# A gated first stage in another order, with the first key pair's weight residual on VectorE

## Chip, cores and metric

The kernel runs on the 8 cores of one Trainium2 chip as one launch. Each core computes 128 of the 1024 rows of the output (a quarter of the batch, half of its 256 tokens), with no exchange between cores. The metric is the device time of the slowest core in microseconds.

## What is computed

`x` is (4, 256, 256), the context is (4, 256, 256), all float32. First comes a gated cross-attention with 16 heads of 16, then two cross-attention layers with 16 heads of 128 over the same context, each with one further key and value (`bias_k`, `bias_v`), then an MLP:

```python
a = layer_norm(ctx) * gamma + beta
Q, K, V = x @ Wq.T, a @ Wk.T, a @ Wv.T                 # 16 heads of 16
x = x + tanh(gate) * (softmax(Q K / 4, masked) @ V) @ Wo.T
for layer in (1, 2):                                    # 16 heads of 128
    q = layer_norm(x) @ wq + bq
    k, v = ctx @ wk + bk, ctx @ wv + bv                 # and bias_k, bias_v as key 257
    x = x + softmax(q k / sqrt(128)) v @ wo + bo
x = x + gelu(layer_norm(x) @ w_fc1 + b_fc1) @ w_fc2 + b_fc2
```

## The kernel before

The five engines' programs are written out by hand, each in its own block of `build_program`, and meet at semaphores (`wait_ge`, `then_inc`). SyncE issues every load.

Matmuls of the context's projections, the scores and the outputs run as three passes (`three_passes`, L265) over operands that are split into a high part (names in H) and a residual (names in L). For the weights `wv` and `wk`, ScalarE makes the high part and GpSimd the residual (`splits_hi`, L710; `splits_lo`, L1076), half a block of four heads at a time, in the order of the tables `ACT_HI` and `POOL_LO`.

A projection of the context is a *fill*: `(V, n, tt)` gives the values of four heads for 128 tokens, `(K, p)` the keys of two heads. Fills are put between the steps of the attention so that TensorE has work while the other engines go through a softmax: `GATED_FILL` names those of the gated stage's steps k, `END_FILL` those at a layer's end, `STEP_FILL` those of the 16 steps p of the two layers. The fills and some other products use three PSUM banks in turn (`ring`); a bank is taken only when its former user has been read (`take_bank`, L388; `released`, L271).

The gated stage starts with a warm-up of ten idle products on TensorE (`keep_warm`), the transposes of the context and of x, the context's norm, Q0, and the first half of its keys (`gated_keys(0)`). The gated values (`gated_rows`, into `a_ps`) come next, then in steps k = 0 to 9 the scores of two heads (`gated_scores`), on VectorE their maxima with the mask (`gated_maxima`), on ScalarE the exponentials, on VectorE the division (`normalise`), on TensorE the transposes of the weights, the fill, the values. VectorE splits the masked queries (`mask_queries`: q0mL), the gated keys (`gated_keys_lo`: k0L) and the context (ctxL); GpSimd prepares the mask (L1100 to L1104) and the difference of the values' biases, `beta_s`, which goes to DRAM and comes back spread over the partitions (`load_beta`).

A step p of the layers gives scores, transposes, a fill, queries, output and values of two heads. The output weights `wo` come in halves into one buffer: `load_wo` waits until both parts of the former half are made (VectorE's `split_wo_hi`, GpSimd's `split_wo_lo`), and VectorE waits for its landing two steps later. SyncE issues in a fixed list, whose later part is sorted by the step in which a buffer comes free (L372 to L380), so a load that waits holds back those behind it.

Ahead of the MLP the last norm is scaled, transposed into `pt_ps` and given its affine (`hT`); idle products stand before and behind the transposes (L664, L666).

Of the kernel before, what the change touches and what calls it, by code (L numbers as in the profile page):

```python
# [16 lines left out]
ACT = mybir.ActivationFunctionType  # L17
F32 = mybir.dt.float32
# [29 lines left out]
QUADS = LAYERS * HEADS // QUAD  # L48
LQ = HEADS // QUAD
# [7 lines left out]
WARM_UP = 10  # L57
VSLOTS = 4
PT_SLOTS = 4
# [23 lines left out]
GATED_FILL = {1: [(V, 0, 0)], 2: [(V, 0, 1)], 3: [(K, 0)], 4: [(K, 1)], 5: [(V, 1, 0)], 6: [(V, 1, 1)], 7: [(K, 2)],  # L83
              8: [(K, 3)], 9: [(V, 2, 0)]}
END_FILL = [
    {"transposes": [], "values": [(V, 2, 1)], "output": [(V, 3, 0), (V, 3, 1)], "norm": [(K, 4)], "queries": [(K, 5)]},
# [4 lines left out]
    0: [(K, 6)], 1: [(K, 7)], 2: [(K, 8)], 3: [], 4: [(K, 9)], 5: [(V, 4, 0)], 6: [(V, 4, 1)], 7: [(V, 5, 0)],  # L91
# [1112 lines left out]
```

## Time and profile before

| what | us |
|---|---|
| median of five runs | 166.38 |
| lowest and highest of the five | 152.49, 168.15 |
| the profiled execution, its own time | 152.94 |
| its span on the slowest core (core 5) | 151.2 |
| spans of the eight cores | 147.3 to 151.2 |
| busy on core 5: TensorE, VectorE, ScalarE, GpSimd | 141.1, 102.3, 101.8, 73.8 |

The profile is of one execution, read on its slowest core; times in it count from the first instruction of that core, and what lies around the span is 1.7 us. A row of the timeline gives the start, the time that the instruction or merged instructions took, the engine (SPq is SyncE's queue), the line, the output and inputs, and in brackets the idle time before it with what ended it. Matmuls are pipelined, so their own times overlap; the distance between two starts tells what a group of them costs.

### The profile page before, as it was taken

The page shows a single profiled execution, that of the slowest core. Times are in us where ns is not written, and L with a number is a line of the kernel's source. Part 1 is how long each engine was busy: PE and PEld are TensorE (multiplying, and loading weights), DVE is VectorE, ACT ScalarE, POOL GpSimd, SP SyncE. Part 2 cuts the span into 40 slices and gives each one's busy share as a digit, 9 for nine tenths or more (in the row PEclk, how much of TensorE's full clock was granted, in tenths as well). Part 3 has the DMA queues.
Part 4 walks back from the last instruction along what each step waited for, and adds up shares of the span by engine and source line. Part 5 has one row for each costly group of instructions (what it writes and reads, how often), then busy time and mean ns, then how long its engine had stood idle before and what let it go on. Part 6 is the DMA issues. An engine that isn't in the chain of part 4 may idle for free.

```text
span 151.2 us, 3307 instructions; the slowest of 8 cores (147.3 to 151.2 us)
## 1 busy us (share of the span) xinstructions
PE 141.1 (93%) x1094; PEld 127.7 (84%) x1094; DVE 102.3 (68%) x325; ACT 101.8 (67%) x276; POOL 73.8 (49%) x81
## 2 busy tenths in 40 slices
PE   7886999999999999999899999999997699999992
PEld 7663678787789999999699899999996699979992
DVE  0654768768575699683988847469799487843471
ACT  3734957997686698797767675658876375636540
POOL 3086573895360098476959900009699454300000
PEclk9999999999999999999999999999999999999999
DMA  5989995899784469889869983039699222000001
GB/s 147 202 281 259 167 254 198 198 229 243 223 249 182 144 207 63 305 202 244 264 191 178 291 176 47 0 122 263 153 75 218 81 69 69 4 0 0 4 0 35
DMA packets 8689, 23.58 MB, mean 156 GB/s; under 512 B 1104, under 2 KB 1488, under 8 KB 8416
## 3 DMA queue, kind: packets, MB, share of 16 engines
q1 hardware_dynamic: 8672, 23.36, 61.1%
q8 instruction: 9, 0.15, 0.4%
q14 instruction: 8, 0.07, 0.2%
HBM read 23.21 MB, written 0.15 MB: 155 GB/s over the span
## 4 chain that ended last, share of the span: by engine, by line
PE 49%; DMA 13%; DVE 12%; ACT 9%; issue 8%; POOL 6%; SPq 2%; ACTq 0%; DVEq 0%
DMA wo_raw<-wo 10%; PE ring L267 6%; PE ring L269 6%; PE ring L268 6%; PE ring L431 6%; PE a_ps L593 5%; ACT pr L726 5%; PE pt_ps L502 4%; DVE pr L878 4%; DMA bv_s<-bv_rows 3%; DVE s L953 2%; PE ring L675 2%; PE sc L445 2%; PE o_ps L269 2%; PE o_ps L267 2%
## 5 line engine op out<-in xcount | busy, mean ns | idle before, releaser
L1089 POOL TENSOR_TENSOR woL<-wo_raw,woH 128x512 fp32r<-128x512 f32 x15 | 19.2, 1283 | 31.9 <-DVE woH L918 31.9
L1081 POOL TENSOR_TENSOR wkL<-wk_raw,wkH 128x512 fp32r<-128x512 f32 x16 | 20.6, 1309 | 7.4 <-ACT wkH L717 7.2
L1081 POOL TENSOR_TENSOR wvL<-wv_raw,wvH 128x512 fp32r<-128x512 f32 x15 | 19.5, 1312 | 8.3 <-ACT wvH L717 8.3
L878 DVE TENSOR_SCALAR_CACHE_REDUCE pr<-pr,rs 128x256 f32<-128x256 f32 x48 | 21.1, 477 | 0.8
L267 PE MATMUL ring<-ctxH,wkH 128*128 128x256 f32 x64 | 19.0, 297 | 0.0
L431 PE MATMUL ring<-hT,wq_raw 128*128 128x128 f32 x128 | 17.0, 276 | 1.6 <-issue 1.6
L734 ACT ACTIVATE pt<-pt_ps 128x512 f32<-128x512 f32 x24 | 14.2, 593 | 5.7 <-PE pt_ps L502 5.6
L268 PE MATMUL ring<-ctxL,wkH 128*128 128x256 f32 x64 | 17.8, 279 | 0.0
L269 PE MATMUL ring<-ctxH,wkL 128*128 128x256 f32 x64 | 17.8, 279 | 0.0
L431 PEld LDWEIGHTS ring<-hT,wq_raw 128*128 128x128 f32 x128 | 15.7, 191 | 2.0 <-issue 1.8
L726 ACT ACTIVATE pr<-sc,nb 128x257 f32<-128x257 f32 x32 | 14.9, 475 | 3.4 <-DVE nb L871 3.0
L502 PE MATMUL pt_ps<-ident,pr 128*128 128x128 f32 x96 | 15.2, 281 | 2.0 <-DVE pr L878 1.6
L894 DVE SCALAR_TENSOR_TENSOR kL<-ring,kH 128x512 fp32r<-128x512 f32 x16 | 11.0, 689 | 7.5 <-ACT kH L741 7.5
L593 PE MATMUL a_ps<-pt,v 128*128 128x128 f32 x120 | 16.0, 276 | 0.0
L761 ACT ACTIVATE aH<-a_ps,prm 128x128 fp32r<-128x128 f32 x30 | 9.4, 365 | 9.7 <-PE a_ps L593 9.7
L502 PEld LDWEIGHTS pt_ps<-ident,pr 128*128 128x128 f32 x96 | 10.6, 141 | 5.5 <-DVE pr L878 4.8
L593 PEld LDWEIGHTS a_ps<-pt,v 128*128 128x128 f32 x120 | 14.7, 191 | 0.3 <-issue 0.2
L267 PE MATMUL ring<-wvH,ctxH 128*128 128x512 f32 x32 | 13.8, 432 | 0.0
L269 PE MATMUL ring<-wvH,ctxL 128*128 128x512 f32 x32 | 12.7, 395 | 0.0
L268 PE MATMUL ring<-wvL,ctxH 128*128 128x512 f32 x32 | 12.6, 395 | 0.0
L751 ACT ACTIVATE qH<-ring,prm 128x128 fp32r<-128x128 f32 x32 | 10.0, 366 | 3.9 <-PE ring L431 3.7
L911 DVE SCALAR_TENSOR_TENSOR aL<-a_ps,prm,aH 128x128 fp32r<-128x128 f32 x30 | 9.1, 344 | 4.9 <-ACT aH L761 4.9
(129 smaller groups left out, 373.7 us busy)
## 6 DMA issues: line engine op xcount, KB each, us to landing
wv_raw<-wv SPq DMA_DIRECT2D x8, 512.0 KB, 7.2
wk_raw<-wk SPq DMA_DIRECT2D x8, 512.0 KB, 6.7
wq_raw<-wq SPq DMA_DIRECT2D x8, 512.0 KB, 7.6
wo_raw<-wo SPq DMA_DIRECT2D x16, 256.0 KB, 5.8
beta<-beta_rows SPq DMA_DIRECT2D x8, 256.0 KB, 7.8
w_s<-w SPq DMA_DIRECT2D x2, 1024.0 KB, 9.6
w0o_s<-w0o SPq DMA_DIRECT2D x1, 512.0 KB, 6.4
rows_b<-out_rows SPq DMA_DIRECT2D x1, 384.0 KB, 7.2
```

The source lines that it names most:

```text
L267: pe.matmul(dst, lhs[0], rhs[0], start=first, stop=False)
L268: pe.matmul(dst, lhs[0], rhs[1], start=False, stop=False)
L269: return pe.matmul(dst, lhs[1], rhs[0], start=False, stop=last)
L431: mm = pe.matmul(dst[:, h * P:(h + 1) * P], wq_raw[:, n % 2, c:c + HD], hT[:, kt, :], start=kt == 0, stop=kt == KT - 1)
L502: mm = pe.transpose(pt_ps[:, c:c + P], pr[:, s % 2, h, tt * P:(tt + 1) * P], ident[:, :])
L593: mm = pe.matmul(heads_bank(p, h), v[:, n % VSLOTS, tt, hh * HD:(hh + 1) * HD], pt[:, (G0 + p) % PT_SLOTS, (h * TT + tt) * P:(h * TT + tt ...
L726: e = act.activation(pr[:, s % 2, h, 0:width], src[:, h, 0:width], ACT.Exp, bias=nb[:, s % 2, h:h + 1], scale=scale, accum_out=sm[:, s % 2 ...
L734: act.activation(pt[:, s % PT_SLOTS, :], pt_ps[:, :], ACT.Copy).then_inc(pt_cp, 1)
L878: t = dve.tensor_scalar(pr[:, s % 2, h, 0:SEQ], pr[:, s % 2, h, 0:SEQ], rs[:, s % 2, h:h + 1], None, ALU.mult, ALU.add, accum_out=told[:, ...
L894: dve.scalar_tensor_tensor(kL[:, n % VSLOTS, hh:hh + 2, 0:SEQ], ring_bank((K, p))[:, :].rearrange("p (h t) -> p h t", h=2), SCALE, as_f32( ...
L1081: pool.tensor_tensor(half(flat(lo[:, n % WSLOTS]), h), half(raw[:, n % 2, :], h), as_f32(half(flat(hi[:, n % WSLOTS]), h)), ALU.subtract). ...
L1089: pool.tensor_tensor(half(flat(woL[:, n % 2]), h), half(wo_raw[:, :], h), as_f32(half(flat(woH[:, n % 2]), h)), ALU.subtract).then_inc(wo_ ...
```

## The change

1. The gated stage. The warm-up has five products; two more stand between the transposes of x and those of the normed context. The gated values come in two halves (`gated_rows(tt)`), with `gated_scores(0)` between them, and the second half of the gated keys follows. The fills of the stage start with the keys: K0 in step 0, K1 in step 1, then V00 and so on, ten fills instead of nine. ScalarE makes ctxH behind k0H instead of ahead of the affine, and takes the first exponentials ahead of its loop. VectorE makes q0mL in two halves with k0L between them, and ctxL behind them.
2. The weights of keys are split by pairs of heads (`weight_half`), and for the first two blocks they are loaded by pairs too. One table, `SPLITS`, gives the order for both engines. The residual of the first pair is made by VectorE behind the first maxima; GpSimd makes that of the second.
3. SyncE loads x and the parameters ahead of w0q; ScalarE's queue loads the biases (in 32 pieces of 128, for 8 of 512 before) and the mask; wk(0) is loaded ahead of the wait for `beta_done`, wv(0) behind it. `beta_s` is written to DRAM in eight copies, and each sixteen partitions read one of them. The mask takes two passes instead of three.
4. Five slots for keys instead of four, and the fills of the later steps move with it: K8 and K9 in steps 0 and 1, V31 in step 2, none in steps 3 and 4.
5. The last norm is scaled and transposed in two halves, into two banks; two idle products instead of four stand behind it.

```diff
-WARM_UP = 10
+WARM_UP = 5
+KSLOTS = 5
-GATED_FILL = {1: [(V, 0, 0)], 2: [(V, 0, 1)], 3: [(K, 0)], 4: [(K, 1)], 5: [(V, 1, 0)], 6: [(V, 1, 1)], 7: [(K, 2)],
-              8: [(K, 3)], 9: [(V, 2, 0)]}
+GATED_FILL = {0: [(K, 0)], 1: [(K, 1)], 2: [(V, 0, 0)], 3: [(V, 0, 1)], 4: [(K, 2)], 5: [(K, 3)], 6: [(V, 1, 0)],
+              7: [(V, 1, 1)], 8: [(K, 4)], 9: [(K, 5)]}
-    0: [(K, 6)], 1: [(K, 7)], 2: [(K, 8)], 3: [], 4: [(K, 9)], 5: [(V, 4, 0)], 6: [(V, 4, 1)], 7: [(V, 5, 0)],
+    0: [(K, 8)], 1: [(K, 9)], 2: [(V, 3, 1)], 3: [], 4: [], 5: [(V, 4, 0)], 6: [(V, 4, 1)], 7: [(V, 5, 0)],
-ACT_HI = {-12: [(V, 0, 0), (V, 0, 1)], -10: [(K, 0, 0), (K, 0, 1)], -9: [(V, 1, 0)], -8: [(V, 1, 1)],
...
-POOL_LO = {-12: [(V, 0, 1)], -10: [(K, 0, 0), (K, 0, 1)], -9: [(V, 1, 0)],
...
+SPLITS = {-12: [(K, 0, 0), (K, 0, 1)], -11: [(V, 0, 0), (V, 0, 1)], -10: [(K, 1, 0)], -9: [(K, 1, 1)],
...
...
+            def load_wk_pair(n, h):
+                sp.dma_start(weight_half(K, quad_view(wk_raw[:, n, :]), h),
+                             weight_half(K, quad_view(wk[n]), h)).then_inc(d_wk_pair[n][h], 16)
...
             sp.dma_start(flat(c_rows[:, :, :]), ctx_rows).then_inc(d_crows, 16)
-            sp.dma_start(flat(w0q_s[:, :, :]), w0q).then_inc(d_w0q, 16)
             sp.dma_start(x[:, :], x_rows).then_inc(d_x, 16)
             sp.dma_start(prm[:, :], cols).then_inc(d_prm, 16)
+            sp.dma_start(flat(w0q_s[:, :, :]), w0q).then_inc(d_w0q, 16)
             sp.dma_start(flat(w0k_s[:, :, :]), w0k).then_inc(d_w0k, 16)
-            sp.dma_start(mask8[:, :], mask_rows).then_inc(d_mask, 16)
-            sp.dma_start(flat(bv_s[:, :, :]), bv_rows).then_inc(d_bv, 16)
             sp.dma_start(flat(w0v_s[:, :, :]), w0v).then_inc(d_w0v, 16)
+            load_wk_pair(0, 0)
+            load_wk_pair(0, 1)
+            sp.wait_ge(beta_done, 1)
+            sp.dma_start(bass.AP(tensor=beta_rows.tensor, offset=beta_rows.offset, ap=[
+                [BW, BPARTS], [QUADS * QW, BCOPIES], [1, BW]]),
+                beta_s[:, :].unsqueeze(1).to_broadcast([BPARTS, BCOPIES, BW])).then_inc(d_rows_out, 16)
             load_wv(0)
-            load_wk(0)
-            sp.wait_ge(beta_done, 1)
-            sp.dma_start(beta_rows, beta_s[:, :]).then_inc(d_rows_out, 16)
+            load_beta(0)
+            load_wk_pair(1, 0)
+            load_wk_pair(1, 1)
             load_wv(1)
             sp.dma_start(flat(w0o_s[:, :, :]), w0o).then_inc(d_w0o, 16)
-            load_beta(0)
-            load_wk(1)
             load_beta(1)
...
             mm.then_inc(x_tr, 1)
+            keep_warm(2)
...
             gated_keys(0)
-            gated_rows()
+            gated_rows(0)
+            gated_scores(0)
+            gated_rows(1)
+            gated_keys(1)
+            pe.wait_ge(c_lo, 1)
             for k in range(G0 + 2):
                 if k >= 2:
                     transposes(k - 2)
                 if k == 1:
-                    gated_keys(1)
                     gated_scores(k)
-                    pe.wait_ge(c_lo, 1)
                 fill(GATED_FILL.get(k, []))
-                if k < G0 and k != 1:
+                if 1 < k < G0:
                     gated_scores(k)
...
             keep_warm(9)
-            norm_transposes(NORMS - 1)
-            keep_warm(4)
+            for kt in range(KT):
+                pe.wait_ge(ln_xn, TT + NORMS - 1 + kt)
+                pe.transpose((pt_ps, a_ps)[kt][:, 0:P], xn[:, kt * P:(kt + 1) * P], ident[:, :]).then_inc(ln_tr, 1)
+            keep_warm(2)
...
             load_table(ACT.Sqrt, 0)
+            for i in range(2):
+                act.dma_start(bv_s[:, i, :], bass.AP(tensor=bv_rows.tensor, offset=bv_rows.offset + i * QW, ap=[
+                    [2 * QW, QUADS], [BW, QW // BW], [1, BW]])).then_inc(d_bv, 16)
+            act.dma_start(mask8[:, :], mask_rows).then_inc(d_mask, 16)
...
-            act.wait_ge(c_tr, 1)
-            act.activation(flat(ctxH[:, :, :]), o_ps[:, :], ACT.Copy).then_inc(c_hi, 1)
             norm_affine(0, 0, anT[:, 0, :], context_bank(0)[:, 0:SEQ])
...
             gated_keys_hi(0)
+            act.wait_ge(c_tr, 1)
+            act.activation(flat(ctxH[:, :, :]), o_ps[:, :], ACT.Copy).then_inc(c_hi, 1)
+            splits_hi(GATED_AT - 1)
...
+            mask_queries(0)
+            gated_keys_lo(0)
+            mask_queries(1)
             dve.wait_ge(c_hi, 1)
             dve.tensor_tensor(flat(ctxL[:, :, :]), o_ps[:, :], as_f32(flat(ctxH[:, :, :])),
                               ALU.subtract).then_inc(c_lo, 1)
-            mask_queries()
-            gated_keys_lo(0)
-
-            dve.wait_ge(wv_hi[0], 1)
-            dve.tensor_tensor(half(flat(wvL[:, 0]), 0), half(wv_raw[:, 0, :], 0), as_f32(half(flat(wvH[:, 0]), 0)),
-                              ALU.subtract).then_inc(wv_lo[0], 1)
             dve.wait_ge(mask_ready, 1)
             gated_maxima(0)
+            dve.wait_ge(wk_hi[0], 1)
+            dve.tensor_tensor(weight_half(K, wkL[:, 0], 0), weight_half(K, quad_view(wk_raw[:, 0, :]), 0),
+                              as_f32(weight_half(K, wkH[:, 0], 0)), ALU.subtract).then_inc(wk_lo[0], 1)
             gated_values_copy()
...
-            pool.tensor_copy(maskb[:, :], mask8[:, :]).then_inc(mask_s, 1)
+            pool.tensor_scalar(maskb[:, :], mask8[:, :], -1.0, 3.0e38, ALU.add, ALU.mult).then_inc(mask_s, 1)
             pool.wait_ge(mask_s, 1)
-            pool.tensor_scalar(maskb[:, :], maskb[:, :], 1.0, 3.0e38, ALU.subtract, ALU.mult).then_inc(mask_s, 1)
-            pool.wait_ge(mask_s, 2)
-            pool.tensor_scalar(maskb[:, :], maskb[:, :], 10.0, None, ALU.mult).then_inc(mask_ready, 1)
+            pool.tensor_scalar(maskb[:, :], maskb[:, :], 10.0, 1.0, ALU.mult, ALU.mult).then_inc(mask_ready, 1)
```

TensorE in the gated stage, before, from the gated values (`a_ps`) on; `sc` takes the scores, `ring2` the gated keys, `ring0` the first fill, which is V00 here (`wvH`):

```order
L491 MATMUL a_ps<-w0v_s,anT 128x256 x4
L517 MATMUL sc<-k0H,q0mH 128x256 x2
L517 MATMUL sc<-k0L,q0mH 128x256 x2
L517 MATMUL sc<-k0H,q0mL 128x256 x2
L482 MATMUL ring2<-anT,w0k_s 128x256 x2
L517 MATMUL sc<-k0H,q0mH 128x256 x2
L517 MATMUL sc<-k0L,q0mH 128x256 x2
L517 MATMUL sc<-k0H,q0mL 128x256 x2
L267 MATMUL ring0<-wvH,ctxH 128x512
L268 MATMUL ring0<-wvL,ctxH 128x512
L269 MATMUL ring0<-wvH,ctxL 128x512
```

In the change, from the first half of the gated keys on:

```order
L495 MATMUL ring2<-anT,w0k_s 128x256 x2
L502 MATMUL a_ps<-w0v_s,anT 128x256 x2
L527 MATMUL sc<-k0H,q0mH 128x256 x2
L527 MATMUL sc<-k0L,q0mH 128x256 x2
L527 MATMUL sc<-k0H,q0mL 128x256 x2
L502 MATMUL a_ps<-w0v_s,anT 128x256 x2
L495 MATMUL ring2<-anT,w0k_s 128x256 x2
L264 MATMUL ring0<-ctxH,wkH 128x256
L265 MATMUL ring0<-ctxL,wkH 128x256
```

The scores stand between two halves of the gated values, the second half of the keys has moved ahead of the second scores, and the first fill is K0 (`wkH`), which comes ahead of the second scores.

VectorE from the affine of the normed context to the first maxima (the four rows on `s0` and `nb`), before:

```order
L966 TENSOR_SCALAR anT<-pt_ps,prm 128x256
L969 TENSOR_TENSOR ctxL<-o_ps,ctxH 128x512
L933 SCALAR_TENSOR_TENSOR q0mL<-ring0,prm,q0mH 128x256 x2
L938 TENSOR_TENSOR k0L<-ring2,k0H 128x256
L975 TENSOR_TENSOR wvL<-wv_raw,wvH 128x512
L953 ISA s0,nb<-sc,maskb 128x256
L953 ISA nb 128x1
L953 ISA s0,nb<-sc,maskb 128x256
L953 ISA nb 128x1
```

In the change:

```order
L991 TENSOR_SCALAR anT<-pt_ps,prm 128x256
L955 SCALAR_TENSOR_TENSOR q0mL<-ring0,prm,q0mH 128x256
L960 TENSOR_TENSOR k0L<-ring2,k0H 128x256
L955 SCALAR_TENSOR_TENSOR q0mL<-ring0,prm,q0mH 128x256
L997 TENSOR_TENSOR ctxL<-o_ps,ctxH 128x512
L975 ISA s0,nb<-sc,maskb 128x256
L975 ISA nb 128x1
L975 ISA s0,nb<-sc,maskb 128x256
L975 ISA nb 128x1
L1002 TENSOR_TENSOR wkL<-wk_raw,wkH 128x2x256
```

The context's residual ctxL has moved behind those of the queries and keys; the residual of wv ahead of the maxima is gone, and one of wk stands behind them.

VectorE from the first division (`rs`, then `pr`) to the second, before:

```order
L875 RECIPROCAL rs<-sm 128x2
L878 TENSOR_SCALAR pr,told<-pr,rs 128x256 x2
L938 TENSOR_TENSOR k0L<-ring2,k0H 128x256
L875 RECIPROCAL rs<-sm 128x2
L878 TENSOR_SCALAR pr,told<-pr,rs 128x256 x2
```

In the change:

```order
L900 RECIPROCAL rs<-sm 128x2
L903 TENSOR_SCALAR pr,told<-pr,rs 128x256 x2
L919 SCALAR_TENSOR_TENSOR kL<-ring0,kH 128x2x256
L960 TENSOR_TENSOR k0L<-ring2,k0H 128x256
L900 RECIPROCAL rs<-sm 128x2
L903 TENSOR_SCALAR pr,told<-pr,rs 128x256 x2
```

The residual of K0's keys (`kL`) stands ahead of that of the gated stage's second half of keys (`k0L`, read from `ring2`).

## Rows read from the trace of the kernel before

**Rows 1.** Windows of core 5: stretch, its length, each engine's busy time, PEclk, DMA.

```profile
10.00:15.00 5.00, 3.62 (x22) 2.55 (x23) 2.08 (x8) 1.54 (x4) 3.62 (x6) 1.00 0.88 269
...
20.00:60.00 40.00, 39.85 (x341) 34.59 (x340) 29.67 (x100) 32.41 (x85) 22.63 (x26) 1.00 0.75 199
...
60.00:80.00 20.00, 19.32 (x156) 18.57 (x155) 15.03 (x49) 15.54 (x47) 13.72 (x15) 1.00 0.84 235
...
110.00:120.00 10.00, 7.86 (x66) 7.28 (x65) 7.79 (x25) 6.52 (x21) 7.64 (x7) 1.00 0.79 135
```

**Rows 2.** Cores: span and mean granted clock of a core whose windows have no holes.

```profile
core 2: 147.3 us, clock 1.000
```

**Rows 3.** Chain of waits, core 5, first stage: start us, us, what.

```profile
3.51 4.55 DMA bv_s<-bv_rows
...
8.13 1.26 POOL beta_s L1097
...
9.82 1.09 POOL maskb L1102
...
13.92 0.42 DVE s L953
...
14.75 0.63 PE sc L517 x5
...
16.29 0.90 DVE pr L878 x4
```

**Rows 4.** Timeline of core 5, 6 to 22 us: start us, us, engine, instruction.

```profile
6.58 0.58 ACT L776 ACTIVATE ctxH<-o_ps 128x512 fp32r<-128x512 f32 x1
...
7.62 0.68 DVE L969 TENSOR_TENSOR ctxL<-o_ps,ctxH 128x512 fp32r<-128x512 f32 x1
...
9.18 0.38 ACT L698 ACTIVATE k0H<-ring 128x256 fp32r<-128x256 f32 x1
...
9.19 0.88 DVE L933 SCALAR_TENSOR_TENSOR q0mL<-ring,prm,q0mH 128x256 fp32r<-128x256 f32 x2 [0.89 <-ACT q0mH L780]
...
9.76 1.99 PE L491 MATMUL a_ps<-w0v_s,anT 128*128 128x256 f32 x8 [0.62 <-DMA w0v_s<-w0v]
...
9.98 0.41 DVE L938 TENSOR_TENSOR k0L<-ring,k0H 128x256 fp32r<-128x256 f32 x1
...
13.31 0.69 DVE L975 TENSOR_TENSOR wvL<-wv_raw,wvH 128x512 fp32r<-128x512 f32 x1 [2.92 <-ACT wvH L717]
...
19.23 0.39 PE L517 MATMUL sc<-k0H,q0mH 32*128 32x256 f32 x2
...
20.20 0.36 PE L267 MATMUL ring<-ctxH,wkH 128*128 128x256 f32 x1
...
21.79 0.39 PE L517 MATMUL sc<-k0H,q0mH 32*128 32x256 f32 x2
```

**Rows 5.** Groups of instructions and of loads (size, us to landing), core 5.

```profile
L1081 POOL TENSOR_TENSOR wkL<-wk_raw,wkH 128x512 fp32r<-128x512 f32 x16 | 20.6, 1309 | 7.4 <-ACT wkH L717 7.2
...
L894 DVE SCALAR_TENSOR_TENSOR kL<-ring,kH 128x512 fp32r<-128x512 f32 x16 | 11.0, 689 | 7.5 <-ACT kH L741 7.5
...
wo_raw<-wo SPq DMA_DIRECT2D x16, 256.0 KB, 5.8
...
w0v_s<-w0v SPq DMA_DIRECT2D x1, 256.0 KB, 5.7
```

**Rows 6.** Timeline of core 2, SyncE and VectorE, around a load of output weights.

```profile
66.94 0.33 SPq L339 DMA_DIRECT2D wo_raw<-wo  x1
...
73.73 0.49 DVE L918 CAST woH<-wo_raw 128x512 fp32r<-128x512 f32 x1
```

**Rows 7.** Timeline of core 5 ahead of the last layer's matmuls.

```profile
140.95 1.06 PE L445 MATMUL sc<-zero 128*128 128x128 f32 x8
...
141.15 0.73 DVE L1048 TENSOR_SCALAR hT<-pt_ps,prm 128x128 f32<-128x128 f32 x2 [0.54 <-PE pt_ps L398]
```

**Rows 8.** Windows of core 7, columns as in group 1.

```profile
15.00:20.00 5.00, 5.00 (x19) 3.90 (x18) 3.20 (x16) 3.60 (x13) 2.52 (x2) 0.50 0.83 144
```

More of the change, by code:

```diff
@@ L223, in build_program @@
         d_bv, d_rows_out = sem("d_bv"), sem("d_rows_out")
+        d_wk_pair = [[sem(f"d_wk{n}_pair{h}") for h in range(2)] for n in range(2)]
         d_wo = [sem(f"d_wo{h}") for h in range(2)]
@@ L484, in gated_keys, with gated_rows @@
                 mm.then_inc(k0_mm, 1)
-            def gated_rows():
-                dst = a_ps
+            def gated_rows(tt):
                 pe.wait_ge(d_w0v, 16)
-                for tt in range(TT):
-                    for kt in range(KT):
-                        mm = pe.matmul(dst[:, tt * HID:(tt + 1) * HID], anT[:, kt, tt * P:(tt + 1) * P],
-                                       w0v_s[:, kt, :], start=kt == 0, stop=kt == KT - 1)
+                for kt in range(KT):
+                    mm = pe.matmul(a_ps[:, tt * HID:(tt + 1) * HID], anT[:, kt, tt * P:(tt + 1) * P],
+                                   w0v_s[:, kt, :], start=kt == 0, stop=kt == KT - 1)
                 mm.then_inc(v0_mm, 1)
@@ L849, in _, with norm_stats @@
         def _(dve):
-            def norm(i, srcs, dsts, done):
+            def norm_stats(srcs, done):
                 for t, src in enumerate(srcs):
-                    if i == 0:
-                        dve.wait_ge(d_crows, 16)
                     dve.bn_stats(ln_st[:, t, :], src).then_inc(ln_stat, 1)
@@ L960, in _ @@
             dve.memset(eps[:, :], EPS).then_inc(consts, 1)
-            norm(0, [c_rows[:, t, :] for t in range(TT)], [c_n[:, t, :] for t in range(TT)], 0)
+            dve.wait_ge(d_crows, 16)
+            norm_stats([c_rows[:, t, :] for t in range(TT)], 0)
+            norm_root(0, TT)
+            norm_scale(0, [c_rows[:, t, :] for t in range(TT)], [c_n[:, t, :] for t in range(TT)])
             dve.wait_ge(x_tr, 1)
@@ L1042, in _ @@
             dve.wait_ge(o_mm, LAYERS * LP)
[L1043 to L1045 removed]
+            norm_stats([o_ps[:, 0:HID]], TT + LAYERS)
+            norm_root(NORMS - 1, 1)
+            dve.wait_ge(ln_rs, NORMS)
+            for kt in range(KT):
+                c = slice(kt * P, (kt + 1) * P)
+                dve.tensor_scalar(xn[:, c], o_ps[:, c], ln_mv[:, 0, 0:1], ln_rstd[:, 0:1],
+                                  ALU.subtract, ALU.mult).then_inc(ln_xn, 1)
             c = C_LN + (NORMS - 1) * 2 * KT
             for kt in range(KT):
[L1048 removed]
+                dve.wait_ge(ln_tr, NORMS + kt)
+                dve.tensor_scalar(hT[:, kt, :], (pt_ps, a_ps)[kt][:, 0:P],
                                   prm[:, c + kt:c + kt + 1], prm[:, c + KT + kt:c + KT + kt + 1],
@@ L1076, in splits_lo @@
             def splits_lo(step):
-                for kind, n, h in POOL_LO.get(step, []):
+                for kind, n, h in SPLITS.get(step, []):
                     raw, hi, lo, ready, done = {
@@ L1116, in _ @@
                     pool.wait_ge(kb_lo, 1)
-                    for n in range(VSLOTS):
+                    for n in range(KSLOTS):
                         key_bias(n)
```

121 lines of the change are left out of this document (66 added, 55 removed).

## Prediction

> **What bounds the kernel now.** I read the windows of the slowest core first [rows 1]. From 20 to 60 us TensorE is busy for 39.85 of 40 us: there its own work sets the time, and whatever it has already done when it enters that stretch comes off the end. Before 20 us it has gaps (3.62 busy of 5 between 10 and 15), and later two holes: 0.68 between 60 and 80, 2.14 between 110 and 120. Core 2, with the same code, has neither of the holes, and its span is 147.3 [rows 2] against 151.2. So there are two stocks to win from: the gaps of the first stage, which every core has, and the holes, 2.82 us on the core that ends last.
>
> Then the chain of waits [rows 3]. In the first stage it hangs on a small load: bv_s lands at 8.06 (3.51 + 4.55), GpSimd subtracts for 1.26, makes the mask in three passes (one shown: 1.09), and VectorE takes the first maxima only at 13.92, behind a split of wv (0.69, from 13.31) [rows 4]. TensorE's second scores come at 14.75. Last, the timeline [rows 4] for what each step of the new order costs.
>
> **The change part by part.**
>
> *The first stage.* I follow it to the fourth gated scores, scores(3). Before, the third scores start at 19.23 and the fourth at 21.79, with three fills (V00, V01, K0) behind them; in the change four fills (K0, K1, V00, V01) stand ahead of scores(3). A fill is worth 1.59 (20.20 to 21.79) [rows 4], so the mark to beat is 21.79 + 1.59 = 23.38.
>
> First, when VectorE can take the first maxima. On ScalarE the 0.58 of ctxH leaves the place ahead of the affine and goes behind k0H; I take 0.5 of it, so k0H, which ended at 9.18 + 0.38 = 9.56, ends near 9.05. Behind it VectorE has k0L 0.41, the second q0mL 0.44 (half of 0.88) and ctxL 0.68 [rows 4]: 10.6. The mask must be there by then. If bv_s lands no earlier than before, at 8.06, GpSimd needs a quarter of 1.26 (128 columns instead of 512) and two passes at 1.09: 10.55, just in time; its load now stands first on ScalarE's queue, so I cost it at nothing. If that cover is gone, each us that it lands later costs one.
>
> Second, when TensorE can give the scores. The new order puts the first half of the gated rows ahead of scores(0), and these rows waited for w0v_s until 9.76 [rows 4], 5.7 after its issue [rows 5]. The two loads taken from SyncE's list ahead of it let it be issued about 0.95 sooner, but the bytes ahead of it stay the same. Its landing is not shown for the new order: at the latest 9.76, at the earliest 8.8; I take the middle, 9.25. From there half of the rows (1.0 of 1.99), scores(0) 0.63 [rows 3], the other half 1.0 and the second half of the keys, about 1.0 as well: K0 can start at 12.85. On VectorE the maxima begin at 10.9, take 0.83 (13.92 to 14.75 [rows 3]), then comes the residual of the first key pair, 0.69 by the wv row of the same size [rows 4]: 12.45. So TensorE's row sets K0, at t = 12.85 (12.4 to 13.35 over the bounds). On GpSimd the residual takes 1.31 [rows 5], which would end at 13.05: moving it to VectorE is worth only 0.2 here, because w0v_s is nearly as late.
>
> Third, from t to scores(3). K0 1.59, scores(1) 0.63, the maxima 0.83: t + 3.1. Then VectorE normalises (0.90 [rows 3] and a short reciprocal, 1.1 together), splits the keys of K0 (0.69 [rows 5]) and of the gated stage (0.41 [rows 4]): t + 5.3. The last of these frees ring2, the bank that V00 writes, so V00 starts there and not earlier. TensorE's own work up to that point is K0, scores, K1 and a set of transposes, 1.59 + 1.59 + 0.97 (scores and transposes, 19.23 to 20.20) = 4.15: a new wait of 1.2 us, in two pieces. V00 puts scores(2) at t + 6.95, and the stretch from there to scores(3) is the old one with one fill in it, 21.79 - 19.23 = 2.56: t + 9.5 = 22.35. That is 1.03 ahead of the mark: **-1.0** (-0.5 to -1.5). Of the old gap, the 13.92 that becomes 10.9, two thirds is given back by this new wait and by w0v_s.
>
> *SyncE's list.* wv, beta, the second wk pair and w0o now stand behind the wait for beta's subtraction. Nothing that is needed before V00 stands there but wv(0), which V00 needs at 18; wk(0) and wv(0) have merely changed places. I cost it at nothing; the cover is gone if wv(0) lands later than some 14, as ScalarE and GpSimd take some 4 us over its two halves. The wk pairs and the eightfold write of beta change the shape of the transfers and hardly their sum.
>
> *The steps of the first layer.* V31 and K9 move forward, so two steps in a row (3 and 4) have no fill. The output weights have one buffer of two halves: the load issued at 66.94 was needed at 73.73, 6.8 later [rows 6]. A step without its fill is up to 1.59 shorter, which leaves 5.2 to 5.4 against 5.8 to landing [rows 5]: **+0.3** to 0.4 on VectorE; 0 where the load is quick, 1.4 where it is slow. I take 0.3. The fifth slot for keys lets K8 and K9 be made sooner and costs nothing on a path.
>
> *The end.* The last norm goes in two halves, and four idle products become two: half of 1.06 for the eight matmuls of the four [rows 7] is 0.5, if the affine (0.73 for two halves) keeps pace, which ends one half, 0.36, sooner: **-0.4** (-0.3 to -0.5).
>
> *The sum* is made against the profiled execution, 152.94: 152.94 - 1.0 - 0.4 + 0.3 = 151.84, by the bounds 150.9 to 153.5. It is near the lowest of the five runs (152.49) and not near their median (166.38); I predict for executions like the profiled one. I round to **151.8**.
>
> **The rivals.**
>
> *The holes close (150 and below).* The end is set by the core with the worst holes. Wk's load and K4's splits leave step 0, which lets the output weights' loads start sooner, and the cores leave the first stage more alike: core 7 ran at half clock from 15 to 20 (0.50 [rows 8]), behind a wait like the 1.38 us that core 5 stood idle between 10 and 15, and that wait is gone. For it speaks that core 2 has no hole; against it that the second layer's list of loads, where 2.14 of the 2.82 lies, is not touched. Without the holes the time is 151.8 - 2.8 = 149.0, 2.6% faster.
>
> *A cold array (slower).* The warm-up falls from ten products to five, and the array waits between its few transposes until Q0. Core 7 shows that a stretch with gaps costs half the clock: 0.50 between 15 and 20, at 1.2 GHz [rows 8]. The mechanism decides if the granted clock is still half when Q0 starts. Then Q0 and the keys' two halves (3.0) and the rows and scores (2.6) take twice as long, 5.6 more, of which the wait for w0v_s hides about one: 151.8 + 4.6 = 156.4, 2.3% slower; if the clock comes back by the first keys, 153.8. Against it: two products are added between the transposes of x and those of the context.
>
> The Trainium skill (TensorE: Matmul & The Clock Gate, section "What's actually happening") has the array start at half rate and get every pulse only once it has been kept busy; the trace agrees on core 7, where the clock fell behind a gap. By that rule alone a shorter warm-up speaks against this change, and the time would be the one of this rival.
>
> *The holes grow.* With steps 3 and 4 short, the slow core's load of output weights costs 1.4 and not 0.3, and w0v_s lands at 9.76: 151.8 + 1.1 + 0.5 = 153.4.
>
> **How the numbers follow.** The forecast 0.55 (its own range 150.6 to 153.2), the holes close 0.23, the holes grow 0.15, the cold array 0.07. The predicted time is 151.8. The range reaches into the closing holes and past the growing ones: 148.4 to 154.4; what is left out is the lower half of the first rival and the cold array. About 2% (3.06 us) is what a measurement of this kernel tells from no change. Faster by more than that means under 149.9: most of the first rival and the edge of the forecast, 0.24. Slower means over 156.0: half of the cold array and a little of the growing holes, 0.06. Within 2%: 0.70.
>
> **What would show it.** Right: the first maxima near 10.9; K0's first matmul near 12.85 and V00's 5.3 behind it, with waits on VectorE of 1.2 in all ahead of it; scores(3) near 22.35; core 2 at about 146. The terms are wrong if w0v_s lands outside 8.8 to 9.8, if GpSimd's mask and not the scores ends the wait of the first maxima, or if V00 waits for its own weights. The prediction is wrong if the clock at Q0 is half, or if the hole between 110 and 120 on the slowest core is under 0.5 or over 3.

## The result, and the profile after

| | changed kernel | kernel before | ratio, 95% interval |
| --- | --- | --- | --- |
| first measurement, median | 170.69 us (6 runs, 169.36 to 173.51) | 160.71 us (10 runs, 152.34 to 168.15) | 1.118 [1.101, 1.135] |
| second measurement | 157.29 and 157.68 us | 152.68 to 153.62 us | 1.028 [1.024, 1.032] |

In all 14 executions on record of the first measurement one or two pairs of neighbouring cores ran at a granted clock of about 0.81 (as in some executions of the kernel before), so that 1.118 doesn't measure the change; the second row, and the ratios below, compare executions in which no pair does so and neither die lags the other, and only undisturbed cores are compared. The change makes the kernel 2.8% slower. The forecast was 151.8 us, no difference of 2%.

Spans and clocks of three cores of the profiled execution:

```profile
core 0: 146.7 us, clock 1.000
...
core 2: 165.7 us, clock 0.821
...
core 7: 153.9 us, clock 0.978
```

Cores 2 and 3 are the pair at 0.81 in this execution. Of the other six, core 0 shows what was forecast, and core 7, the longest, what sets the time where no pair is at 0.81. Core 0, timeline (start us, us, engine, line), to be held against [rows 4]:

```profile
6.70 0.34 SPq L373 DMA_DIRECT2D beta_rows<-beta_s  x1
...
11.08 0.42 DVE L975 CUSTOM_DVE_ANT_0 s<-sc,maskb 128x256 f32<-128x256 f32 x1
...
11.72 0.72 SPq L337 DMA_DIRECT2D beta<-beta_rows  x1
12.49 1.22 SPq L328 DMA_DIRECT2D wk_raw<-wk  x2
...
12.61 0.36 PE L264 MATMUL ring<-ctxH,wkH 128*128 128x256 f32 x1
...
17.57 0.50 PE L264 MATMUL ring<-wvH,ctxH 128*128 128x512 f32 x1 [0.27 <-DVE k0L L960]
17.59 0.63 ACT L736 ACTIVATE wkH<-wk_raw 128x512 fp32r<-128x512 f32 x1 [2.64 <-DMA wk_raw<-wk]
...
18.13 0.50 ACT L746 ACTIVATE pr<-s,nb 128x256 f32<-128x256 f32 x1
...
19.24 0.17 DVE L900 RECIPROCAL rs<-sm 128x2 f32<-128x2 f32 x1 [1.72 <-ACT pr L746]
...
20.38 0.65 PE L513 MATMUL pt_ps<-ident,pr 128*128 128x128 f32 x4 [0.60 <-DVE pr L903]
...
22.38 0.38 PE L527 MATMUL sc<-k0H,q0mH 32*128 32x256 f32 x2
```

First maxima at 11.08 (forecast 10.9), K0 at 12.61 (12.85), V00 at 17.57 (18.15), scores(3) at 22.38 (22.35). But the line at 17.59 was in no step of the forecast: ScalarE stood 2.64 us for weights of the second block of keys, the first pair of the two in that block (K2; the expectations below call the whole block the second key pair). SyncE issued both pairs at 12.49 only, behind the load of beta at 11.72, which waits until beta, whose write was issued at 6.70, is in DRAM. The exponentials of step 1 stood behind ScalarE's wait. On core 0 that costs TensorE 0.60. Core 7, where ScalarE had these weights five us later:

```profile
12.65 1.21 SPq L328 DMA_DIRECT2D wk_raw<-wk  x2
...
22.51 0.63 ACT L736 ACTIVATE wkH<-wk_raw 128x512 fp32r<-128x512 f32 x1 [6.95 <-DMA wk_raw<-wk]
...
24.16 0.17 DVE L900 RECIPROCAL rs<-sm 128x2 f32<-128x2 f32 x1 [5.93 <-ACT pr L746]
...
25.30 1.12 PE L513 MATMUL pt_ps<-ident,pr 128*128 128x128 f32 x4 [4.80 <-DVE pr L903]
```

The reader follows one wait through three engines: 6.95 on ScalarE, 5.93 on VectorE, 4.80 on TensorE. And then the four transposes take 1.12 instead of 0.65: the clock has fallen. Windows of core 7, columns as in [rows 1]; the first stretch answers [rows 1], whose core had 3.62 there, the second has a mean of 0.66 granted, that is TensorE went between 2.4 and 1.2 GHz:

```profile
10.00:15.00 5.00, 4.84 (x32) 3.88 (x32) 3.72 (x10) 4.52 (x14) 1.94 (x4) 1.00 0.56 149
20.00:30.00 10.00, 5.20 (x30) 3.74 (x33) 3.44 (x16) 5.19 (x14) 5.33 (x13) 0.66 0.77 259
...
80.00:100.00 20.00, 19.74 (x145) 18.31 (x144) 14.48 (x43) 13.12 (x35) 12.00 (x11) 1.00 0.66 211
```

So the gap of the first stage is closed (1.38 us idle of 5 in [rows 1]), and a wider one, a wait of 4.80 with half clock behind it, stands ten us later.

The load itself was not later than before. The kernel before, core 5, issues it at the same time, and its ScalarE comes to the copy only at 25.76, without a wait:

```profile
12.76 0.43 SPq L319 DMA_DIRECT2D wk_raw<-wk  x1
...
25.76 1.16 ACT L717 ACTIVATE wkH<-wk_raw 128x512 fp32r<-128x512 f32 x2
```

### The profile page after: what moved, and what is told of

Read it like the earlier page. It is cut to its first block, busy times and chain, and to the rows that moved or that the text cites. A ratio compares the mean times of both kernels' runs of the same rounds, so it can differ in the third digit from the quotient of the medians.

```text
span 167.1 us, 3290 instructions; the slowest of 8 cores (146.7 to 167.1 us)
## 1 busy us (share of the span) xinstructions
PE 159.2 (95%) x1084; PEld 147.1 (88%) x1084; DVE 104.7 (63%) x326; ACT 102.6 (61%) x276; POOL 71.3 (43%) x80
## 4 chain that ended last, share of the span: by engine, by line
PE 84%; DMA 10%; ACT 2%; DVE 1%; issue 1%; SPq 0%; POOL 0%; ACTq 0%; DVEq 0%
PE ring L443 10%; PE a_ps L605 10%; PE ring L264 10%; PE ring L265 9%; PE ring L266 9%; PE pt_ps L513 8%; DMA wk_raw<-wk 5%; DMA bv_s<-bv_rows 3%; PE o_ps L266 3%; PE o_ps L265 3%; PE o_ps L264 3%; PE ring L689 3%; PE sc L264 3%; PE sc L265 3%; PE sc L266 3%; DMA beta_rows<-beta_s 2%
## 5 line engine op out<-in xcount | busy, mean ns | idle before, releaser
L1113 POOL TENSOR_TENSOR wkL<-wk_raw,wkH 128x512 fp32r<-128x512 f32 x14 | 17.9, 1292 | 13.2 <-ACT wkH L736 13.2
L264 PE MATMUL ring<-ctxH,wkH 128*128 128x256 f32 x64 | 20.9, 327 | 0.0
L443 PE MATMUL ring<-hT,wq_raw 128*128 128x128 f32 x128 | 19.8, 307 | 0.0
L513 PE MATMUL pt_ps<-ident,pr 128*128 128x128 f32 x96 | 17.4, 313 | 2.5 <-DVE pr L903 2.5
L443 PEld LDWEIGHTS ring<-hT,wq_raw 128*128 128x128 f32 x128 | 18.7, 223 | 0.3
L605 PE MATMUL a_ps<-pt,v 128*128 128x128 f32 x120 | 18.6, 308 | 0.0
L605 PEld LDWEIGHTS a_ps<-pt,v 128*128 128x128 f32 x120 | 17.4, 222 | 0.2 <-issue 0.2
L513 PEld LDWEIGHTS pt_ps<-ident,pr 128*128 128x128 f32 x96 | 12.6, 156 | 4.4 <-DVE pr L903 3.3
L264 PEld LDWEIGHTS ring<-ctxH,wkH 128*128 128x128 f32 x64 | 14.1, 220 | 0.3
L265 PEld LDWEIGHTS ring<-ctxL,wkH 128*128 128x128 f32 x64 | 14.1, 220 | 0.1
```

The source lines that it names most:

```text
L264: pe.matmul(dst, lhs[0], rhs[0], start=first, stop=False)
L265: pe.matmul(dst, lhs[0], rhs[1], start=False, stop=False)
L443: mm = pe.matmul(dst[:, h * P:(h + 1) * P], wq_raw[:, n % 2, c:c + HD], hT[:, kt, :], start=kt == 0, stop=kt == KT - 1)
L513: mm = pe.transpose(pt_ps[:, c:c + P], pr[:, s % 2, h, tt * P:(tt + 1) * P], ident[:, :])
L605: mm = pe.matmul(heads_bank(p, h), v[:, n % VSLOTS, tt, hh * HD:(hh + 1) * HD], pt[:, (G0 + p) % PT_SLOTS, (h * TT + tt) * P:(h * TT + tt ...
L1113: pool.tensor_tensor(weight_half(kind, lo[:, n % WSLOTS], h), weight_half(kind, quad_view(raw[:, n % 2, :]), h), as_f32(weight_half(kind, ...
```

## The experiments

**The changed kernel again.**

> The changed kernel itself once more, beside the others of this call on one chip. Theory 'the late weights also bring the throttle' (the kernels whose second key pair lands late show a pair of cores at a granted clock of 0.81 in most executions: 27 of 31 so far with the variants, against 10 of 23 of the kernel before): at least 8 of 10 executions have such a pair here too, and an execution without one takes 155 to 158 us. Rival 'it is the chip and chance': about half of the executions have one, as in the kernel before on the same chip.

Measured: 157.29 and 157.68 us, ratio 1.028 [1.024, 1.032], and 157.85 in a third execution without a pair at 0.81, which the ratio leaves out: slower, as expected of such executions. A pair at 0.81 showed in 3 of 6 executions: the rival (chip and chance) is the nearer one, and no later reading rests on that clock.

**The weights early.** The loads of the second block of key weights go ahead of the load that waits for beta.

```diff
             load_wv(0)
-            load_beta(0)
             load_wk_pair(1, 0)
             load_wk_pair(1, 1)
+            load_beta(0)
```

> The loads of the second key pair (wk 1, both halves) stand ahead of the beta(0) load in SyncE's list instead of behind it; nothing else differs from the changed kernel. Theory 'late weights': they are issued from about 8 us instead of 12.5 and land at about 13 to 14.5 us, ScalarE's copy of them finds them there, transposes(1) begins at about 20.0 us on every core instead of 20.4 to 22.8, no TensorE idle of over 1 us stands before scores(3), the granted clock holds 1.0 from 20 to 30 us, and the cores at granted clock 1.0 take 145.5 to 148 us where those of the changed kernel take 146.5 to 156. Rival 'the DMA queues are full anyway': they land at 17 us or later as before and the spans do not move. Neither says anything of the cores at a granted clock of 0.81: theory 'hole first, throttle after' would have these go too (all cores under 151 us, about 149 us in all), rival 'early dense stretch' keeps at least one pair of cores at 0.81 in each execution, 163 to 172 us.

Measured: 151.87 to 153.18 us, ratio 0.997 [0.994, 1.001]. All eight cores of the profile show clock 1.000; spans 146.5 to 151.4. Core 7 of this kernel:

```profile
8.51 1.31 SPq L328 DMA_DIRECT2D wk_raw<-wk  x2
...
15.79 0.62 ACT L736 ACTIVATE wkH<-wk_raw 128x512 fp32r<-128x512 f32 x1
...
20.37 0.66 PE L513 MATMUL pt_ps<-ident,pr 128*128 128x128 f32 x4
...
22.36 0.38 PE L527 MATMUL sc<-k0H,q0mH 32*128 32x256 f32 x2
```

Issued 4.1 us earlier, the weights wait for ScalarE instead of ScalarE for them, TensorE's idle of 4.80 is gone, and scores(3) start at 22.36, on the core that was the worst of the undisturbed ones. Two lines moved take back all that the change had cost (1.028 to 0.997). The spans of the best cores hardly moved, as only the worst ones had paid, and pairs at 0.81 did not go (6 of 10 executions): "hole first, throttle after" is refuted.

**The same hole, cured on ScalarE.** The loads stay late; the copy moves a step down.

```diff
-SPLITS = {-12: [(K, 0, 0), (K, 0, 1)], -11: [(V, 0, 0), (V, 0, 1)], -10: [(K, 1, 0)], -9: [(K, 1, 1)],
+SPLITS = {-12: [(K, 0, 0), (K, 0, 1)], -11: [(V, 0, 0), (V, 0, 1)], -9: [(K, 1, 0), (K, 1, 1)],
```

> ScalarE's copy of the first half of the second key pair's weights goes one step down ScalarE's order, behind the exponentials of step 1; the loads stay as late as in the changed kernel. Theory 'ScalarE's order': what makes the hole is that the exponentials stand behind a copy whose data are not there, so transposes(1) comes at about 20 us as where the weights are early, and the hole at 20 to 23 us goes; but the copy then waits in step 2 in front of the exponentials(2) and of the copy out of the transposes, so on the cores where the weights land at 21 to 22 us about 1 to 2 us of the wait are left: undisturbed spans 146.5 to 152, mean 149 to 150, against 150.9 of the changed kernel. Rival 'it is the landing itself, and TensorE wants the weights': the spans stay at a mean of 150.5 to 151.5.

Measured: 153.34 to 154.66 us, ratio 1.006 [1.001, 1.010], undisturbed spans 146.1 to 152.9, mean 148.8 to 149.5. On core 6 ScalarE stands for the weights until 22.61, as late as on the worst core above, but the transposes come at 20.25:

```profile
20.25 0.66 PE L513 MATMUL pt_ps<-ident,pr 128*128 128x128 f32 x4
...
22.61 1.34 ACT L736 ACTIVATE wkH<-wk_raw 128x512 fp32r<-128x512 f32 x2 [3.64 <-DMA wk_raw<-wk]
```

So it is ScalarE's order that made the hole: a landing as late does no harm to these transposes when the copy stands behind the exponentials. The rest of the wait went where it was expected. Core 6, waits of TensorE and of ScalarE (us in total, times, longest):

```profile
PE a_ps L542 <- ACT pt L754: 2.7, 1, 2.7
```

```profile
ACT wkH L736 <- DMA wk_raw<-wk: 3.6, 1, 3.6
```

**The residual on GpSimd**, the part named in the title, first in the changed kernel, then with the early loads (there also those of the second value weights):

```diff
-            dve.wait_ge(wk_hi[0], 1)
-            dve.tensor_tensor(weight_half(K, wkL[:, 0], 0), weight_half(K, quad_view(wk_raw[:, 0, :]), 0),
-                              as_f32(weight_half(K, wkH[:, 0], 0)), ALU.subtract).then_inc(wk_lo[0], 1)
...
+            pool.wait_ge(wk_hi[0], 1)
+            pool.tensor_tensor(weight_half(K, wkL[:, 0], 0), weight_half(K, quad_view(wk_raw[:, 0, :]), 0),
+                               as_f32(weight_half(K, wkH[:, 0], 0)), ALU.subtract).then_inc(wk_lo[0], 1)
             pool.wait_ge(wk_hi[0], 2)
-            pool.wait_ge(wk_lo[0], 1)
```

> The residual of the first key pair's weights goes back from VectorE to GpSimd; the rest of the changed kernel stays. Theory 'this part is small': GpSimd needs about 1.3 us for it where VectorE needs about 0.7, K0 starts 0 to 1 us later than 12.6 us, and spans at granted clock 1.0 move by -0.3 to +1.0 us. Rival 'it is VectorE's new work that makes the holes': V00 and the second maxima come 0.7 us earlier and the spans of undisturbed cores fall by 0.5 us or more. On the cores at a granted clock of 0.81: theory 'early dense stretch' says unchanged (a pair in each execution, 163 to 172 us).

> The two early loads, and the residual of the first key pair's weights on GpSimd instead of VectorE, that is without the part of the change that stands in its name. Theory 'this part is worth a few tenths': one residual takes 1.3 us on GpSimd where VectorE takes 0.7, K0 starts 0.2 to 1.2 us later than with VectorE, the copy of V00's operands 0.7 us earlier; the sum is -0.3 to +0.7 us on the spans, 151.5 to 153.5 us in all, no difference by 2%. Rival 'it carries the early start': K0 is 1.5 us or more later and the time 153.5 to 154.5.

Measured: 156.49 us for the first (157.45 in another execution without a pair at 0.81), against 157.29, 157.68 and 157.85 of the changed kernel, which were measured on another chip; 151.02 to 153.17 us for the second, ratio 0.997 [0.993, 1.001], where the same loads with VectorE's residual gave 0.996 [0.990, 1.002] (below). The first comparison is weak, as it hangs on single executions; neither shows a difference. Core 1 of the second says why:

```profile
11.14 1.28 POOL L1138 TENSOR_TENSOR wkL<-wk_raw,wkH 128x512 fp32r<-128x512 f32 x1 [0.86 <-ACT wkH L736]
11.43 0.42 DVE L975 CUSTOM_DVE_ANT_0 s<-sc,maskb 128x256 f32<-128x256 f32 x1
...
12.85 0.47 PE L264 MATMUL ring<-ctxH,wkH 128*128 128x256 f32 x1
```

GpSimd ends at 12.42, before TensorE is through with the rows and keys; K0 comes 1.42 behind the first maxima, with VectorE 1.53 behind (11.08 to 12.61 above).

**Warm-up and a later start.** Ten warm-up products; and TensorE waiting for `wv_lo` ahead of its first fill.

> Ten warm-up products at the start instead of five. Theory 'short warm-up': the granted clock stays 1.0 through 8 to 12 us on the cores that fell to 0.5 there (two of the six undisturbed ones in the profile), each of these gains 0.5 to 1.0 us at the first matmuls, and the others pay 0 to 0.5 us. Rival 'the gaps between the loads set it': the same number of cores falls to 0.5 before 12 us. Theory 'early dense stretch': a pair at 0.81 in each execution still.

> TensorE waits for the residuals of the first value weights before its first filling projection, so that the run of projections begins at about 16 to 18 us instead of 12.6; the work is the same. Theory 'early dense stretch' (a pair of cores falls to a granted clock of 0.81 because the projections begin at 12.6 us, close behind the first products and at one moment on all cores): the pairs at 0.81 go from every execution to about half of them, as in the kernel before, and the undisturbed cores take 3 to 5 us more (150 to 158 us). Rival 'it is the load of the whole program, whenever it begins': a pair stays at 0.81 in each execution, from the later start on, and the time is 168 to 176 us.

Measured: 158.17 us in the one undisturbed execution with ten products; in its profile no undisturbed core was at half clock before 12 us, but neither was one of the kernel with the early key loads and five products. So it is inconclusive whether five products made the cold start of cores 1 and 5 (below). The later start: 158.69 us undisturbed, spans 152.2 to 156.9, a wait of 3.8 us on TensorE and a granted clock of 0.50 behind it on all eight cores; a pair at 0.81, or two, in 4 of 5 executions. That speaks against "early dense stretch", which expected one in about half of them; five executions don't settle it.

**The value weights early too**, as the loads above, and `load_wv(1)` also ahead of `load_beta(0)`.

> The loads of the second key pair and of the second value weights both stand ahead of the beta(0) load. Theory 'everything behind the beta wait is late': the wk load that landed at 30.6 us on the slowest core and w0o come 0.5 to 1 us earlier, PE's loss of 0.3 to 0.6 us in each of 20 to 30 and 30 to 40 us on that core goes, and the slowest core gains about 0.5 us; the beta rows land later (about 20 us) and no wait for them is seen. Rival 'the beta rows are what is late': VectorE's first value sum waits for beta, a new hole of 0.5 to 2 us opens between 18 and 24 us, and the cores take 147.5 to 153 us.

Measured: 151.86 to 153.79 us, ratio 0.996 [0.990, 1.002]; slowest core of the profile 150.2 instead of 151.4. There is no wait for the first beta, as the theory said; VectorE waits 0.6 to 1.7 us for a later one, near 48 us, on six cores. Within the noise of the kernel before and of the other. What is left sits where the steps have no fill; here core 4, its window and the copy of `wo` that VectorE waits for in it:

```profile
80.00:100.00 20.00, 17.98 (x136) 16.72 (x135) 12.80 (x33) 11.38 (x27) 5.90 (x7) 1.00 0.44 148
```

```profile
81.65 0.43 DVE L943 CAST woH<-wo_raw 128x512 fp32r<-128x512 f32 x1 [2.47 <-DMA wo_raw<-wo]
```

**Three attempts on that hole.** V31 from step 2 to step 4 (with the key loads alone early); VectorE's normalisation ahead of its copy of wo; four large loads later (these two with both loads early).

```diff
-    0: [(K, 8)], 1: [(K, 9)], 2: [(V, 3, 1)], 3: [], 4: [], 5: [(V, 4, 0)], 6: [(V, 4, 1)], 7: [(V, 5, 0)],
+    0: [(K, 8)], 1: [(K, 9)], 2: [], 3: [], 4: [(V, 3, 1)], 5: [(V, 4, 0)], 6: [(V, 4, 1)], 7: [(V, 5, 0)],
```

```diff
-                        split_wo_hi(p // 2, p % 2)
                         normalise(G0 + p)
+                        split_wo_hi(p // 2, p % 2)
```

```diff
-                later += [(done_at[V, n - 2], load_wv, n), (BETA_AT[n], load_beta, n),
-                          (done_at[K, n - 2], load_wk, n), (2 * (n - 2) - 1, load_wq, n)]
+                later += [(done_at[V, n - 2] + (2.5 if n >= 6 else 0), load_wv, n), (BETA_AT[n], load_beta, n),
+                          (done_at[K, n - 2] + (2.5 if n >= 7 else 0), load_wk, n), (2 * (n - 2) - 1, load_wq, n)]
...
-            later += [(5, load_w2), (7, load_w1), (-4.5, load_rows)]
+            later += [(6.8, load_w2), (7, load_w1), (-4.5, load_rows)]
```

> The second key pair's loads ahead of the beta(0) load, and the projection V30-31 second half moved from step 2 to step 4, which had none. Theory 'the empty steps 3 and 4': the waits of up to 1.5 us for the probabilities at the transposes between 76 and 90 us (VectorE stands behind a wo load there, on three of eight cores) go, those cores fall from 149.7 to 151.4 to about 148.5 to 149.5, and the slowest core sets 150.5 to 152 us of time against 152 to 153 with the loads alone. Rival 'the hole only moves': step 3 or the steps behind show the same 1 to 1.5 us, and the time stays at 152 to 153 us.

> The two early loads (second key pair and second value weights ahead of the beta(0) load), and in each step of the layers VectorE normalises the probabilities ahead of its copy of the next half of wo, not behind it. Theory 'VectorE stands behind the wo load': the waits of 0.6 to 1.5 us of TensorE for the probabilities between 80 and 100 us, on three to four of eight cores, fall under 0.4 us, busy time there goes from 18.0 to 18.9 up to 19.7 us, spans are 146.5 to 149 on every core, and the time is 150.0 to 151.0 us, ratio to the kernel before 0.98 to 0.985. Rival 'the wait moves on': VectorE still stands at the wo load, now ahead of the value sums and of the next maxima, TensorE waits as long one item later, and the time stays at 151.5 to 153.5 us.

> The two early loads; besides, in the first layer SyncE issues the loads of the value weights 6 and 7, of the last key weights and of w2 (1 MB) two to three steps later, behind the halves of wo that VectorE waits for there. Theory 'the wo half shares the DMA engines': the halves issued at 73.5 and 77.5 us land in 3 to 4.5 us instead of up to 6 to 8, the waits of 1.0 to 1.5 us of TensorE for the probabilities at 80 to 90 us fall under 0.5 us on every core, and the time is 150.0 to 151.5 us, ratio to the kernel before 0.98 to 0.99. Rival 'the later loads are late themselves': ScalarE waits for the value weights 6 at step 6 or for the keys 7 at step 8, a hole of over 1 us opens behind 88 us, and the time is 152 to 156 us.

Measured: 157.49 and 159.79 us, ratio 1.035 [1.027, 1.044]; 157.94 to 158.02, ratio 1.034 [1.028, 1.040]; 152.57 to 154.46, ratio 0.997 [0.993, 1.002]. The first two are as slow as the change itself, and again an engine that works in order stands at a load with work behind it that TensorE wants at once. Core 3 of the first (its profiled execution took 160.08 us), TensorE, VectorE and two issues of SyncE:

```profile
PE pt_ps L513 <- DVE pr L903: 4.9, 1, 4.9
```

```profile
DVE woH L943 <- DMA wo_raw<-wo: 5.9, 1, 5.9
```

```profile
74.02 0.59 SPq L337 DMA_DIRECT2D beta<-beta_rows  x1
...
75.32 0.37 SPq L349 DMA_DIRECT2D wo_raw<-wo  x1
```

Core 5 of the second:

```profile
PE o_ps L264 <- DVE aL L936: 4.2, 1, 4.2
```

In the first, VectorE came to its copy no sooner: 5.1 us after the issue of the half of wo at 75.32, where core 7 with the key loads early has 5.6. But the half was there 11.0 us after its issue and not 8.1. One thing that the edit did to it shows in SyncE's list: the beta load at 74.02 waits for the sum of V31, which now comes later, and the half of wo behind it is issued just after two other loads. Why it then takes three us longer isn't shown. In the second the half took 11.1; with the normalisation ahead, the split of the sums (aL) stands behind that copy instead, and the output products wait. In both the wait moved on, as the rivals said and I had not expected; but it also grew, from 1.5 to over 4, and both times lie above the rivals' too. Moving the loads cleared the stretch on six of eight cores, and moved the hole to the next; the time is in the rival's range. Core 2:

```profile
80.00:100.00 20.00, 19.88 (x153) 18.84 (x152) 13.45 (x35) 12.95 (x33) 7.06 (x8) 1.00 0.64 182
100.00:120.00 20.00, 18.10 (x148) 17.30 (x148) 17.32 (x55) 14.56 (x46) 14.90 (x12) 1.00 0.65 172
```

**The old tail**, with the early loads: the last norm whole, four products as before.

> The two early loads, and the last norm as in the kernel before (one whole scaling, both transposes behind it, four products between). Theory 'the tail gives 0.2 to 0.4 us' (from the start of the nine products to the last sum 10.14 us before, 9.80 to 9.92 with the halves): 10.1 us on each core for this stretch, and 151.9 to 153.5 us in all. Rival 'nothing, TensorE waits elsewhere': the same 9.8 to 9.9 us.

Measured: 151.56 to 153.24 us, ratio 0.998 [0.994, 1.002]. Chain of core 4, from the nine products to the last sum:

```profile
133.95 2.01 PE sc L457 x18
...
136.24 0.89 PE sc L457 x8
137.13 3.57 PE ring L687 x32
...
143.63 0.42 DVE res L1087
```

and the same in the changed kernel, core 0:

```profile
134.65 2.01 PE sc L457 x18
...
137.00 0.45 PE sc L457 x4
137.45 3.75 PE ring L689 x32
...
144.13 0.43 DVE res L1093
```

From the start to the last layer's matmuls it is 3.18 and 2.80, so 0.38 less; but these then take 3.75 and not 3.57, as they start with one half. To the end it is 10.10 and 9.91: the halves are worth 0.2. No version beat the kernel before by 2%.

## Why the prediction was wrong, step by step

*SyncE's list, "cost at nothing": the step that failed.* It asked what V00 needs and checked wv(0). It didn't ask which of ScalarE's copies had been moved forward: that of the first pair of the second block of key weights went from step 4 to step 1 (-7 to -10 in the tables), while its load stayed behind the load that waits for beta to be in DRAM (issued at 12.5 to 12.8 in both kernels). ScalarE takes its items in order, so a copy that TensorE needs three steps later stopped exponentials that it needed at once: 2.64 to 6.95 us on ScalarE, up to 4.80 on TensorE, where the forecast had nothing. Two experiments show it from both sides: the load made early (0.997) and the copy made late (1.006), against 1.028.

*The price.* Against core 7 of the kernel with early loads, core 7 is 4.9 us late at the transposes behind the wait (25.30 and 20.37) and 6.8 late two scores on (32.37 and 25.58), so the slow stretch behind the wait (0.52 granted from 25 to 30) adds 1.9. At the last gated scores it is 5.6, as the core with early loads has small gaps of its own up to there. The instructions of the gated scores' line in the changed kernel and then with the early loads (count, shortest, median and longest ns, first and last start us):

```profile
L527 PE MATMUL sc<-k0H,q0mH x16: 359/382/577, 11.0 to 41.5; 32*128 32x256 f32 x16
```

```profile
L527 PE MATMUL sc<-k0H,q0mH x16: 379/382/383, 10.8 to 35.9; 32*128 32x256 f32 x16
```

The spans differ by 2.5 only (153.9 and 151.4): core 7 of the early loads loses about 2 us between 80 and 100 and 0.8 between 110 and 120, where core 7 of the changed kernel loses 0.3 and 0.1 (19.74 busy above). That it doesn't because it is late is likely, and not shown.

*The first stage, -1.0: right in its size, on the cores that the hole spared.* On core 0 each mark came within 0.6 us, and scores(3) within 0.03. The 0.03 is partly luck: V00 came 0.58 early (K0 itself 0.24, and the waits for VectorE between the two were 0.5 and not 1.2), and the 0.60 for the late weights put scores(3) back again. With the loads early core 7 has them at 22.36 too, without that wait; there w0v_s, and so K0, came later (13.20). *The residual, "worth only 0.2": nothing.*

*The steps without fill, +0.3: mis-sized.* On the slowest cores with the loads early it is 1.0 to 1.9 (17.98 to 18.9 busy between 80 and 100, where 19.88 is full). The 1.4 of the upper bound was the better value, because the end is set by the slowest core, and the third attempt shows little slack: what its loads gave the one stretch was lost in the next.

*The old holes, 2.82 on the core that ends last: the forecast left them where they were.* They moved. Between 110 and 120 the slowest undisturbed core, core 7, is busy for 9.86 of 10 us, so that hole is under 0.5, one of the prediction's own signs of being wrong; with the loads early core 7 loses 0 between 60 and 80 and 0.8 between 110 and 120, and 2.0 between 80 and 100 instead. What closed there opened elsewhere, so that the cured kernel is at 0.997 only; that the one made the other isn't shown.

*The tail, -0.4: 0.2.* The half that ends sooner starts matmuls that then wait for the other.

*The rivals.* None of the three was the one that came. The cold array did come on cores 1 and 5, and with it the sign that the prediction had named for it: their eight products of Q0 took 2.04 and 1.89 us, on core 0 1.13. Core 1:

```profile
8.35 2.04 PE L484 MATMUL ring<-xt,w0q_s 128*128 128x128 f32 x8 [1.60 <-DMA w0q_s<-w0q]
```

They waited 1.60 and 1.50 us for w0q, and the granted clock was 0.57 and 0.56 from 9 to 12 us, then 1.0 again. From Q0 to scores(2) it is 13.47 us on both and 11.88 on core 0, so it cost 1.6 and not the rival's 4.6, and they ended at 153.5 and 152.4, ahead of core 7. But what this rival brought in, that a gap can cost the clock behind it as well, is a part of the real hole's price, 1.9 us behind 4.8. The Trainium skill (TensorE: Matmul & The Clock Gate, section "HAM oscillation — how this bites in real kernels") tells of a matmul kernel that waits for DMA between its tiles and loses its rate by it; the trace agrees, 0.66 granted from 20 to 30 us on core 7, behind the wait of 4.80. The prediction had applied that to the array's start alone.

## What to carry to other kernels

When a change moves an engine's item forward, go through everything that item waits for and ask whether its producer moved as well. A load that stands in an in-order list behind one that waits for another engine's work is late by that wait, even if it did no harm there before. A copy that can wait must not stand ahead of one that can't: the cheapest cure was to swap two lines. And a hole in TensorE is to be priced on the slowest core, not on the one whose trace looks best, and with the slow stretch behind it, here 1.9 us behind a wait of 4.8.

## What the hardware showed that I had not expected

The same load, issued at 12.5 to 12.7 us on two cores of one execution, was there for ScalarE at 17.59 on core 0 and at 22.51 on core 7; so a term that hangs on a landing can differ by 5 us between cores that run the same program. What makes the difference isn't shown.

The clock of 0.81 goes by pairs: in 12 of the 14 executions of the first measurement one pair of a die had it and the other had not. Core 2 (with core 3) has it from 12.8 us on, while cores 0 and 1 of the same die stay at 1.0 in the same stretch; windows of core 2, then of core 0:

```profile
13.00:22.00 9.00, 6.83 (x43) 5.26 (x41) 3.77 (x17) 4.41 (x12) 4.60 (x5) 0.81 0.92 257
```

```profile
13.00:22.00 9.00, 7.87 (x54) 6.22 (x53) 5.08 (x22) 6.00 (x18) 6.14 (x6) 1.00 0.88 262
```

The Trainium skill (TensorE: Matmul & The Clock Gate, section "Seeing it yourself") describes a peak-current limiter that takes the whole die to 13/16 of the clock; here two of its four cores had 0.81, so the measurement decides, and whether it is that limiter isn't shown. How often it comes differed as much between two measurements of the same program (14 of 14 and 3 of 6 executions) as between the kernels, and what sets it off stays open.
